# A state-space layer of a decoder: inputs of the recurrence in another order, and B's diagonal tiles by way of DRAM

**Trace summary.** One profiled execution on the slowest core, in us unless ns is written; L12 is line 12 of the kernel. 1 busy time (PEld: TensorE's weight loads), 2 busy tenths in 40 slices (PEclk: granted clock), 3 DMA queues, 4 the chain that ended last, 5 costly groups with the idle time before them and its releaser, 6 DMA issues. The chain is left out here.

```text
span 852.6 us, 14789 instructions
## 1 busy us (share of the span) xinstructions
PE 730.3 (86%) x5232; PEld 583.9 (68%) x5232; DVE 529.9 (62%) x1049; ACT 426.1 (50%) x874; POOL 358.5 (42%) x208
## 2 busy tenths in 40 slices
PE   5889997644999487748999989976899999999997
PEld 4677775543789464236677767755788888888886
DVE  5755563766578587359799989937633444434443
ACT  3444543774354366778576777423633333433331
POOL 2610030211053402059999999841134433333333
PEclk9999999676899889969899999999899999999999
DMA  9200000000000001310040301001043434343411
GB/s 338 96 1 2 2 2 1 1 1 1 0 1 1 1 0 24 77 52 1 19 82 2 100 1 51 2 0 33 31 129 107 114 102 125 90 129 94 121 43 49
DMA packets 20754, 43.18 MB, mean 51 GB/s; under 512 B 2331, under 2 KB 11803, under 8 KB 20060
## 3 DMA queue, kind: packets, MB, share of 16 engines
q1 hardware_dynamic: 20700, 42.47, 17.0%
HBM read 41.21 MB, written 1.25 MB: 50 GB/s over the span
## 5 line engine op out<-in xcount | busy, mean ns | idle before, releaser
L1644 DVE TENSOR_TENSOR_SCAN m_h<-m_decay,m_u 128x256 f32<-128x256 f32 x256 | 152.2, 665 | 11.7 <-PE m_u L1693 6.2
L1980 POOL TENSOR_TENSOR e_act<-e_gated,e_share_rows 128x512 f32<-128x512 f32 x48 | 78.8, 1642 | 121.8 <-DVE e_gated L2149 121.8
L1541 ACT ACTIVATE m_decay<-m_deltaT,m_A 128x256 f32<-128x256 f32 x256 | 107.8, 497 | 12.9 <-DVE m_h L1644 12.6
L1609 POOL TENSOR_TENSOR m_h<-m_h,m_C 128x2048 f32<-128x2048 f32 x24 | 109.4, 4579 | 8.9 <-DVE m_h L1644 8.9
L2149 DVE TENSOR_TENSOR e_gated<-e_silu,e_up 128x512 f32<-128x512 f32 x56 | 38.5, 688 | 108.0 <-ACT e_silu L2114 80.8
L1693 PE MATMUL m_u<-m_b_diag,m_dxT 128*128 128x256 f32 x512 | 82.2, 306 | 3.9 <-DVE m_h L1644 3.9
L2114 ACT ACTIVATE e_silu<-e_gate 128x512 f32<-128x512 f32 x56 | 33.6, 600 | 101.8 <-PE e_gate L251 101.8
L1693 PEld LDWEIGHTS m_u<-m_b_diag,m_dxT 128*128 128x128 f32 x512 | 69.4, 198 | 16.5 <-issue 8.5
L1718 PE MATMUL m_y<-m_h,identity 64*64 64x256 f32 x512 | 70.2, 395 | 9.9 <-POOL m_h L1609 9.9
L1718 PE MATMUL m_y_crossed<-m_h,identity 64*64 64x256 f32 x512 | 70.2, 395 | 0.0
L251 PE MATMUL e_out<-e_weights_high,e_act_high 128*128 128x256 f32 x224 | 63.3, 283 | 0.8 <-DVE e_act_low L2185 0.8
(11 more groups left out here) (351 smaller groups left out, 1984.5 us busy)
## 6 DMA issues: line engine op xcount, KB each, us to landing
e_weights<-in_experts SPq DMA_DIRECT2D x28, 384.0 KB, 4.3
m_C<-c_scratch SPq DMA_DIRECT2D x6, 1024.0 KB, 9.3
e_share_rows<-share_scratch SPq DMA_DIRECT2D x16, 384.0 KB, 4.0
e_share_rows<-share_scratch SPq DMA_DIRECT2D x16, 256.0 KB, 3.9
m_wide<-c_scratch SPq DMA_DIRECT2D x2, 1024.0 KB, 8.4
e_share_rows<-share_scratch SPq DMA_DIRECT2D x16, 128.0 KB, 3.2
X<-in_x SPq DMA_DIRECT2D x4, 256.0 KB, 5.3
fsT<-in_fsT SPq DMA_DIRECT2D x1, 1024.0 KB, 7.7
```

Source lines behind the costliest of these rows:

```text
L1541: a = eng.activation(dec[:, k % ND, n, :], keep.delta[:, e, b * S:(b + 1) * S], ACT.Exp, scale=keep.A[:, s:s + 1])
L1609: eng.tensor_tensor(hb[:, at_h, :, :], hb[:, at_h, :, :], keep.C[m % 3], ALU.mult).then_inc(p_r, 1)
L1644: h = eng.tensor_tensor_scan(hb[:, k % NB, n, :], dec[:, k % ND, n, :], inputs[:, n, :], 0.0, ALU.mult, ALU.add)
L1980: eng.tensor_tensor(AC[:, h, :], GU[:, h, :], rows, ALU.mult).then_inc(ac_r.sem, 1)
```

**Starting point.**

| what | value |
|---|---|
| median of 3 runs | 855.97 us (854.84 to 856.39) |
| the profiled execution, time and span | 854.82 us, span 852.6 us |
| mean granted clock of TensorE | 0.936 |
| busy: TensorE / VectorE / ScalarE / GpSimd | 730.3 / 529.9 / 426.1 / 358.5 us |
| last addition to the residual in the sparse layer starts | 290.25 us |
| first gate matmul starts | 305.40 us |
| first scan / last scans end | 377.25 us / 555.5 us |
| mean of one in the scans: VectorE's split / gating / addition to the residual | 0.67 / 0.40 / 0.41 us |
| GpSimd without an idle stretch | 386.58 to 538.57 us |

**Task.**

```python
x = resid * rsqrt(mean(resid * resid, -1) + eps) * norm_w     # resid: layernorm of the residual
skip = x @ W_skip.T
x = silu(conv1d(x @ W_in.T) + conv_b)
delta = softplus(x @ W_d1.T @ W_d2.T + b_d2)
Bt, Ct = x @ W_Bm.T, x @ W_Cm.T
h = exp(delta_t * A) * h + (delta_t * x_t) * b_t              # for every t, E x N states
y = sum_n(h * c_t)
y = (y + x * W_D) * silu(skip)
out = resid + y @ W_out.T
```

**Modification.** The norm of the state-space layer is made for batches 0 and 1 at the end of the sparse layer's block, and for batches 2 and 3 in `scan_inputs`. The loops of `scan_inputs` are written out in one order, in which the first half's delta and B stand between the second half's gates. Softplus uses |z| formed on VectorE (as z - 2 max(z, 0)) in place of ScalarE. The first three slots' delta*x are formed, repeated, turned and split there. The diagonal tiles are no longer made by GpSimd: eight regions of DRAM are zeroed during the first layer, each batch's B is written to the diagonals (places of 4 values), and the tiles are loaded from there, 2 MB for a batch. The turned x, the split weights and the tiles now share memory that other tiles had.

```diff
+    def roots(self, eng, part):
+        at, r, done = slice(TT * 2 * part, TT * 2 * (part + 1)), 3, 2 * (part + 1)
+        eng.wait_ge(self.mv_ready, r * B * TT + TT * done)
+        eng.tensor_scalar(self.ve[:, at], self.mv[:, at, 1], EPS_LN, None, ALU.add).then_inc(self.ve_ready, 2)
+        eng.wait_ge(self.ve_ready, r * B + done)
+        eng.tensor_tensor(self.rstd[:, at], self.ve[:, at], self.mhalf[:, at], ALU.pow).then_inc(self.rstd_ready, 2)
+        eng.wait_ge(self.rstd_ready, r * B + done)
+        eng.tensor_tensor(self.sq[:, at], self.rstd[:, at], self.rstd[:, at], ALU.mult).then_inc(self.ms_ready, 1)
+        eng.wait_ge(self.ms_ready, 3 * part + 1)
+        eng.tensor_tensor(self.ss[:, at], self.sq[:, at], self.mv[:, at, 1], ALU.mult).then_inc(self.ms_ready, 1)
+        eng.wait_ge(self.ms_ready, 3 * part + 2)
+        eng.tensor_scalar(self.ms[:, at], self.ss[:, at], EPS_LN, None, ALU.add).then_inc(self.ms_ready, 1)
+        eng.wait_ge(self.ms_ready, 3 * part + 3)
+        eng.tensor_tensor(self.rms[:, at], self.ms[:, at], self.mhalf[:, at], ALU.pow).then_inc(self.rms_ready, 2)
+    def second(self, eng, b):
+        XR = self.xnT[:, :, :].rearrange("p k (b f) -> p (k b) f", b=2).rearrange("p b (h f) -> p b h f", h=TT)
+        eng.wait_ge(self.rms_ready, b + 1)
+        eng.wait_ge(self.xn_ready, 3 * B * TT + TT * (b + 1))
+        for t in range(TT * b, TT * (b + 1)):
+            eng.tensor_scalar(XR[:, b, t % TT, :], self.XN[:, b, t % TT, :], self.rms[:, t:t + 1], None,
+                              ALU.mult).then_inc(self.xr_ready, 1)
...
+            nm.roots(eng, 0)
...
             statistics(0)
+            for b in range(2):
+                nm.aggregate(eng, 3, b)
+            for b in range(2):
+                nm.scaled(eng, 3, b)
+            for b in range(2):
+                nm.second(eng, b)
             add(1)
             statistics(1)
+            for b in range(2, 4):
+                nm.aggregate(eng, 3, b)
...
         @block.sync
         def _(eng):
             for i in range(2):
-                bc_r.now(eng, i, 0)
+                eng.wait_ge(bc_r, i + 1)
                 at = slice(i * HALF, (i + 1) * HALF)
-                eng.dma_start(keep.c_dram[:, at], bc[NS:2 * NS, at]).then_inc(bc_out, 16)
-                eng.wait_ge(bc_out, 16 * (i + 1))
+                eng.dma_start(keep.c_dram[:, at], bc[NS:2 * NS, at]).then_inc(keep.bc_out, 16)
                 if i == 0:
+                    eng.wait_ge(keep.bc_out, 16)
                     for m in range(2):
                         keep.load_c(eng, m)
+                    eng.wait_ge(keep.diag.zeroed, 16 * 2 * B)
+                eng.wait_ge(bt_r, 2 * i + 2)
+                for b in range(2 * i, 2 * i + 2):
+                    keep.diag.write(eng, b, keep.bT)
+                if i == 0:
+                    eng.wait_ge(keep.diag.written, 16 * 4)
+                    eng.wait_ge(sk_ps, 2 * KE)
+                    keep.load_m(eng, 0)
         @block.gpsimd
         def _(eng):
+            nm.roots(eng, 1)
             eng.memset(cin[:, :, :, 0:KC - 1], 0.0).then_inc(padded, 1)
-            nm.gpsimd(eng, 3, whole=True)
-            eng.wait_ge(nm.rstd_ready, 4 * B)
-            eng.tensor_tensor(sq[:, :], nm.rstd[:, :], nm.rstd[:, :], ALU.mult).then_inc(ms_ready, 1)
-            eng.wait_ge(ms_ready, 1)
-            eng.tensor_tensor(ss[:, :], sq[:, :], nm.mv[:, :, 1], ALU.mult).then_inc(ms_ready, 1)
-            eng.wait_ge(ms_ready, 2)
-            eng.tensor_scalar(ms[:, :], ss[:, :], EPS_LN, None, ALU.add).then_inc(ms_ready, 1)
-            eng.wait_ge(ms_ready, 3)
-            eng.tensor_tensor(rms[:, :], ms[:, :], nm.mhalf[:, :], ALU.pow).then_inc(rms_ready, 1)
-            d1_r.now(eng, 0, 0)
-            eng.wait_ge(nm.xn_ready, 4 * NT)
-            eng.tensor_tensor(nm.X[:, :, :, :], nm.X[:, :, :, :], nm.XN[:, :, :, :], ALU.add)
             nm.sems.clear_stale(eng)
+            eng.wait_ge(in_ps, 2 * KE)
+            eng.wait_ge(nm.xn_ready, 4 * B * TT)
+            eng.tensor_tensor(nm.X[:, :, :, :], nm.X[:, :, :, :], nm.XN[:, :, :, :], ALU.add).then_inc(x_added, 1)
+            eng.wait_ge(x_added, 1)
+            for p in range(KE):
+                eng.wait_ge(dl_r, p + 1)
+                keep.product(eng, p)
...
+            turn(0)
+            turn(1)
+            gates(0, 0)
+            turn(2)
+            gates(0, 1)
+            turn(3)
+            gates(0, 2)
+            gates(0, 3)
+            gates(1, 0)
+            gates(1, 1)
+            for name in ("m_d1", "m_d2", "m_bc"):
+                eng.wait_ge(w[name][1], 16)
+            delta_in(0)
+            states(0, 0, KE)
+            delta_out(0, 0, 2)
+            gates(1, 2)
+            turn_b(0)
+            gates(1, 3)
+            delta_out(0, 2, 4)
+            delta_in(1)
+            delta_out(1, 0, KE)
+            eng.wait_ge(az_r, KE)
+            keep.turn(eng, 0, D2[0])
+            states(1, 0, 2)
+            keep.turn(eng, 1, D2[0])
+            states(1, 2, KE)
+            keep.turn(eng, 2, D2[0])
+            turn_b(1)
...
+            nm.load_table(eng, ACT.Silu)
+            gate(0)
+            x_high(2)
+            gate(1)
+            convolved(0)
+            x_high(3)
+            for u in range(2, KE + 2):
+                gate(u)
+                convolved(u - 1)
+            convolved(KE + 1)
+            keep_d1(0)
+            keep_bc(0)
+            gate(KE + 2)
+            gate(KE + 3)
+            convolved(KE + 2)
+            keep_bt(0)
+            convolved(KE + 3)
+            exps(0, 0, KE)
             eng.activation(keep.A[:, :], a_log, ACT.Exp).then_inc(a_ready, 1)
+            keep_d1(1)
+            logs(0)
             for e in range(KE):
                 eng.activation(keep.skip[:, e, :], nm.ident[:, :], ACT.Copy, scale=w_d[:, e:e + 1])
-            nm.scalar(eng, 3, D2, norm_w, after=x.scalar)
-            nm.load_table(eng, ACT.Silu)
-            with eng.Fori(0, 2) as i:
-                for e in range(KE):
-                    in_ps.now(eng, i, e)
-                    (cv_r.now(eng, i, e - 2) if e >= 2 else cv_r.before(eng, i, e + 2))
-                    eng.activation(cin[:, e % 2, :, KC - 1:], IN[e % 2][:, :].rearrange("p (b t) -> p b t", b=2),
-                                   ACT.Copy).then_inc(cin_r.sem, 1)
-                    sk_ps.now(eng, i, e)
-                    eng.activation(half(keep.gate, e, i), SK[e % 2][:, :], ACT.Silu).then_inc(gt_r.sem, 1)
-                    if e:
-                        cv_r.now(eng, i, e - 1)
-                        eng.activation(half(keep.x2, e - 1, i), cv[:, (e - 1) % 2, :, :].rearrange("p b t -> p (b t)"),
-                                       ACT.Silu, bias=conv_b[:, e - 1:e]).then_inc(x2_r.sem, 1)
-                cv_r.now(eng, i, KE - 1)
-                eng.activation(half(keep.x2, KE - 1, i), cv[:, (KE - 1) % 2, :, :].rearrange("p b t -> p (b t)"),
-                               ACT.Silu, bias=conv_b[:, KE - 1:KE]).then_inc(x2_r.sem, 1)
-            with eng.Fori(0, 2) as i:
-                d1_ps.now(eng, i, 0)
-                d2_ps.before(eng, i, 3)
-                eng.activation(d1[:, :], D1[:, :], ACT.Copy).then_inc(d1_r.sem, 1)
-                bc_ps.now(eng, i, 0)
-                eng.activation(bc[:, bass.ds(i * HALF, HALF)], BC[0:2 * NS, :], ACT.Copy).then_inc(bc_r.sem, 1)
-                bc_r.now(eng, i, 0)
-                bt_ps.before(eng, i, 0)
-                with fresh_addresses(nc):
-                    eng.activation(b_parts[:, :, 0, :], b_rows(i), ACT.Copy).then_inc(bh_r.sem, 1)
-                for e in range(KE):
-                    d2_ps.now(eng, i, e)
-                    (ez_r.now(eng, i, e - 1) if e else ez_r.before(eng, i, KE - 1))
-                    eng.activation(az[:, :], D2[e % 2][:, :], ACT.Abs, bias=b_d2[:, e:e + 1]).then_inc(az_r.sem, 1)
-                    az_r.now(eng, i, e)
-                    lz_r.before(eng, i, e)
-                    eng.activation(ez(e), az[:, :], ACT.Exp, scale=-1.0).then_inc(ez_r.sem, 1)
-                for e in range(KE):
-                    ez_r.now(eng, i, e)
-                    (dl_r.now(eng, i, e - 2) if e >= 2 else dl_r.before(eng, i, e + 2))
-                    eng.activation(lz[:, e % 2, :], ez(e), ACT.Ln, bias=1.0).then_inc(lz_r.sem, 1)
-                bt_ps.now(eng, i, 0)
-                for n in range(2):
-                    turned = BC[:, n * NBLK * NS:(n + 1) * NBLK * NS].rearrange("p (k q n) -> p q k n", k=NBLK, q=NQ)
-                    with fresh_addresses(nc):
-                        eng.activation(keep.bT[:, bass.ds(2 * i + n, 1), :, :, :].rearrange("p a q k n -> p (a q) k n"), turned,
-                                       ACT.Copy).then_inc(bt_r.sem, 1)
+            keep.repeat(eng, 0)
+            keep.repeat(eng, 1)
+            exps(1, 0, 2)
+            keep.high(eng, 0, D2[0])
+            keep.repeat(eng, 2)
```

(239 more changed lines are left out.)

241 lines of the change are left out of this document (99 added, 142 removed).

**Effect.** The edit saved 0.64% of the run time.

The changed kernel takes 851.23 us (848.35 to 852.79, 6 runs) against 856.69 us for the kernel before: the ratio is 0.9936, 95% interval 0.9915 to 0.9957. That is 5.5 us where 24 were forecast, and it lies outside the range.

A forecast was written before the change was run, and what follows sets the result against it. GpSimd was taken to set the recurrence's pace, with VectorE binding after the change. 17 us gained ahead of the first scan and 8 in the scans made 25, so 832 us was predicted, range 823 to 843.

The forecast's parts named there:

- 17 us: Ahead of the first scan: 6 us from the norm, about 8 before the scans, some 5 from overlapping, less about 2.
- The scans: In the recurrence: diagonals taken off GpSimd, VectorE then binds, about 170 us for sixteen slots against 178, 8 us gained.
- 10.3 to 11.2 us a slot: In the scans: VectorE's time for a slot of 16 scans once GpSimd no longer makes the diagonals.
- The norm in the sparse layer: Residual's last addition to first gate matmul: half the norm done while VectorE waits for TensorE, 6 us less of 15.
- overlapping the two halves' gates and delta saves some 5 us: Ahead of the first scan: the two batch halves' gates and delta run beside each other, saving some 5 us.
- Table loads: Ahead of the first scan: additional table loads take about 2 us off the saving from overlapping gates and delta.
- The tail: Last delta to first scan, 12.6 us: three slots' inputs formed earlier, beside the second half's work; about 8 us vanish.
- The path by DRAM: Strongest rival: small-piece writes and a 2 MB load hold back the first scan by 35 us; kernel about 867 us.
- the zeroing of 8 MB: At the kernel's start, beside attention with DMA engines nearly idle: zeroing DRAM should cost nothing.

**Why the prediction was wrong.**

**What made the kernel 5.5 us faster.** The gain is GpSimd's. It had set the pace of the recurrence, with six diagonal tiles of 3.63 us beside its products; without them first to last scan takes 167.2 us in place of 177.6. The kernel before with only these six tiles left out also has 167.2 us there, and took 846.48 us against 855.86. So 10.4 us were gained in the scans, and the rest of the change gave some of it back: from the start to the first scan, where 17 us were to be gained, the profiled execution took 2.6 us longer (379.81 against 377.25 us). About 1.0 of these lies before the sparse layer's last addition, within what executions of one kernel differ by there. Another 4.5 us were lost behind the scans (see what stays open).

**The scans: right, and a little more than forecast.** The prediction had GpSimd set the pace before, VectorE bind at about 170 us after, and 8 us gained. From the first scan to the last it takes 167.2 us, 10.4 less, and GpSimd waits for VectorE 13.1 us there, against 3.4 before (each without its first wait). The figure of 10.3 to 11.2 us a slot that the 170 stand on was loosely added: its own terms, 9.34, 0.67, 0.40 and at times 0.41, give 10.4 to 10.8.

**The norm in the sparse layer: right.** 6 us less were forecast from the residual's last addition to the first gate matmul. It was 5.2 us less, 9.95 in place of 15.15 (the first gate matmul starts at 301.17 us), and 4.7 less to the end of the sixth convolution.

```profile
301.17 2.93 PE L280 MATMUL m_in<-m_b_diag 128*128 128x512 f32 x6 [4.82 <-DVE m_b_diag L1538]
```

**The step that failed: "overlapping the two halves' gates and delta saves some 5 us".** It cost 12.7 us in the last two convolutions in place of saving 5; up to the last delta 50.8 us pass in place of 39.1. The prediction counted the work that is moved beside other work, and did not ask what each engine's own queue does with it. TensorE takes its products in the order in which they are written, and it was not idle there: before, it was busy from 305 to 334 us without a gap. The first half's products with W_d1, W_B, W_C and half of those with W_d2, 8.5 us, were put in front of the second half's last two gates, and VectorE, which was a step ahead, sat idle for 8 of the 18.3 us in which it makes the last two convolutions (5.5 us before). A collision with GpSimd makes up 3.7 more, as told below; together these are nearly the whole 12.7. With these two gates put back ahead of the products, and nothing else changed, the two convolutions took 9.7 us and the stretch ahead of the first scan shrank by 7.3 us. What the earlier products bought in return was little: from the last convolution to the last delta the kernel takes 32.5 us against 33.6, although that now holds three slots' inputs as well.

**Table loads: a term with the wrong sign.** The prediction took off 2 us for additional table loads on ScalarE. There are fewer: from the residual's last addition to the first scan seven before and five after, 1.28 us each. What two fewer were worth on the path no run shows.

**A collision that was already in the profile before, and moved.** GpSimd's 4.5 us addition of the normed input to the residual used to meet the first split of B (3.69 us, where its second takes 0.68, so about 3 us). The change did not create this collision. Now it meets a convolution, of which one instruction takes 4.23 us in place of 0.49; with the addition left out it takes 0.49 and the stretch shrinks by 3.7 us. By the Trainium skill, SBUF — State Buffer, "Who interferes with whom", a `tensor_scalar` of VectorE in a two-port mode contends with GpSimd for one pair of ports under an exclusive lock, and the one that comes second waits for the other's whole instruction. The trace agrees in its times: the instruction of VectorE starts 0.6 us after GpSimd's and ends at 338.96 us, GpSimd's at 338.67. Which mode it ran in, no trace here shows.

**The tail: 5.4 us of the 8 forecast, and the rest was a queue nobody counts as busy.** With three slots' inputs formed ahead, the last delta to the first scan was to shrink from 11.3 us to about 3. It shrank to 6.0, since SyncE issued four writes of B's diagonals (2.76 us) at the very end, and the next block did not start before they were issued. With these issues moved into the next block it is 3.3 us, and 8.0 us are gained, as forecast.

**The path by DRAM, the prediction's strongest rival, cost nothing else that can be seen.** It was to hold the first scan back, by 35 us at the worst. The first batch's tiles were asked for from 349.98 to 354.95 us, and the first product with them started with its block at 376.97, when all engines did. Even with the two gates back, the issues moved and the addition left out, when the first scan came 11 us earlier, nothing waited for a transfer. For the zeroing of 8 MB beside the first layer no cost is to be seen either, but a small one can't be excluded: the sparse layer's last addition starts at 287.1 to 293.5 us in six profiles with the zeroing, and at 288.1 and 290.3 in two without.

**The costs are not a sum.** Two gates put back, the addition left out and the four issues moved would by themselves give 7.3, 3.7 and 2.7 us; together they gave 10.9 in the trace and 10.6 us in time (839.20 against 849.83 us on one chip). Once VectorE is early, TensorE's 9 us of products bind in its place. So of 17 us that the prediction saw ahead of the first scan, about 9 were reached, and that in a kernel that leaves the addition out: from the end of the sixth convolution to the first scan 45.2 us against 50.5 before, and 3.8 us less from the sparse layer's last addition to there.

**What stays open.** From the last scan to the last layer's first gate the profiled executions differ by 4.5 us against the changed kernel, with a granted clock of 0.68 and then 0.50 behind the scans (1.2 GHz being 0.50 and 2.4 GHz 1.00) against 1.00 before. The clock from 548 to 560 us and this stretch go together in the profiles, though not strictly:

| kernel | clock, 548 to 560 us | last scan to first gate, us |
|---|---|---|
| before | 1.00 | 48.9 |
| after | 0.73 | 53.4 |
| changed kernel, another execution | 0.86 | 51.7 |
| before, without the six tiles | 0.86 | 52.5 |
| changed, the four issues moved | 1.00 | 49.1 |
| changed, gates back, issues moved, no addition | 1.00 | 50.8 |

The kernel before without the six tiles loses there too, so the loss does not need the rest of the change. The changed kernel's executions have a mean clock of 0.920 to 0.937, the kernel before's mostly 0.934 to 0.944, and the slower clock goes with the longer time: on one chip the changed kernel took 845.0 and 845.2 us at 0.935 and 0.937, and 849.7 to 851.9 us at 0.922 to 0.927. So some 4 us of the shortfall go with the clock in these traces; that the clock alone makes them, and why it falls there in some executions, was not tested.

**What to carry to other kernels.**

When work is moved "beside" other work, write down each engine's queue in its new order and find the engine that is a step ahead: it pays for everything that is put in front of what it waits for. Start from the stretch's tightest engine (here TensorE, without a gap for 29 us before the change) and not from those with idle time. Look also for what ends a block (here a queue of four DMA issues) and for long GpSimd instructions that will land beside VectorE's path once the order changes.

**What the hardware showed that was not expected.**

- Issuing a write in 1,024 pieces of 16 bytes can keep SyncE for long: four of them took it 2.76 us at the end of the block, 8.77 us at 337 us, where they came 6.5 us after the issue of two loads of 1 MB, and 15.33 us in the kernel with the gates first, where they came directly behind those loads.
- Executions of one kernel on one chip spread over 7 us (845.0 to 851.9), with TensorE's mean granted clock as the visible difference. Stretches between the same instructions say more than times, but not all equally: two profiles of the changed kernel agree to 0.1 us from the last delta to the first scan (6.0) and in the scans (167.2), to 0.2 us in the last two convolutions (18.3 and 18.5), to 0.9 us from there to the last delta (32.5 and 31.6), and to 3.8 us from the start to the sparse layer's last addition.
